# Another order of the first DMA issues in an eight-layer kernel on one core

### What does this kernel compute?

```python
x = x + jnp.tanh(g_xattn[0]) * _L0_xattn_ref(_layernorm(x), ctx_1024)   # softmax(q @ ctx.T) @ ctx
x = x + jnp.tanh(g_ffn[0]) * _L0_ffn_ref(_layernorm(x), w_gate, w_up, w_down)   # fp4-quantised weights
# then blocks 1 to 3: attention with projections, feed-forward; the last one is a mixture of experts
...
```

### What was edited?

SyncE's list begins with the identity and tile 0 of x, then come the gates, the other three tiles of the first piece, the turned context and the six small arrays of layer 1, the last seven gate segments, the second piece of x, the masks, and only then the up segments. ScalarE issues the context rows first and then six gate segments. The three first-waited arrays are now identity, tile 0 and context rows; the turned context counts with the small arrays, and step -1 of TensorE and step 0 of VectorE (tile 1) wait for the rest of the first piece.

```diff
-        def load_gate_up(eng, which, done):
-            for a, z in gate_up_segments():
-                if a // FI == which:
-                    src, q = fp4_in[which], a - which * FI
-                    ...
+        ACT_SEGMENTS = 6
+
+        def load_gate_up(eng, which, done, first=0, last=None):
+            for a, z in [c for c in gate_up_segments() if c[0] // FI == which][first:last]:
+                src, q = fp4_in[which], a - which * FI
+                ...
@@ start_tensor
-                    pe.wait_ge(ld["small"], 16 * 6)
+                    pe.wait_ge(ld["small"], 16 * 7)
...
-                    if (t + 2) % 4 == 0:
+                    if (t + 2) % 4 == 0 and t > -2:
                         pe.wait_ge(ld[f"x{(t + 2) // 4}"], 16)
+                    if t == -1:
+                        pe.wait_ge(ld["x0"], 16)
@@ start_scalar
-            load_gate_up(act, 0, ld["fp4_gate"])
+            act.dma_start(ctx1[:], ctx_r).then_inc(ld["ctx"], 16)
+            load_gate_up(act, 0, ld["fp4_gate"], last=ACT_SEGMENTS)
@@ start_vector
-                    if (t + 1) % 4 == 0:
+                    if (t + 1) % 4 == 0 and t > -1:
                         dve.wait_ge(ld[f"x{(t + 1) // 4}"], 16)
+                    if t == 0:
+                        dve.wait_ge(ld["x0"], 16)
...
                     dve.wait_ge(ld["masks"], 16 * 5)
-                    dve.wait_ge(ld["small"], 16 * 6)
+                    dve.wait_ge(ld["small"], 16 * 7)
@@ sync
-            load_x(0)
             sp.dma_start(ident[:], tables["ident"]).then_inc(ld["ctx"], 16)
-            sp.dma_start(ctxT[:], ctx_t).then_inc(ld["ctx"], 16)
-            sp.dma_start(ctx1[:], ctx_r).then_inc(ld["ctx"], 16)
+            sp.dma_start(xt(0), x_in[0:P, :]).then_inc(ld["ctx"], 16)
             sp.dma_start(small[:, 16:25], gates).then_inc(ld["gate"], 16)
-            load_gate_up(sp, 1, ld["fp4_up"])
+            sp.dma_start(x[:, D:4 * D].rearrange("p (t d) -> p t d", t=3),
+                         x_in[P:4 * P, :].rearrange("(t p) d -> p t d", p=P)).then_inc(ld["x0"], 16)
+            sp.dma_start(ctxT[:], ctx_t).then_inc(ld["small"], 16)
+            load_small(sp, 1, ("WqT", "Wk", "Wv", "qb", "bk", "bv"))
+            load_gate_up(sp, 0, ld["fp4_gate"], first=ACT_SEGMENTS)
             load_x(1)
             ... (five masks)
-            load_small(sp, 1, ("WqT", "Wk", "Wv", "qb", "bk", "bv"))
+            load_gate_up(sp, 1, ld["fp4_up"])
             sp.dma_start(scratch[2]["Wk"], attn_in[2]["Wk"]).then_inc(ld["wk2"], 16)
```

More of the change, by code:

```diff
@@ L796, in flamingo @@
         GU_SEGMENTS = len(gate_up_segments()) // 2
-        def load_gate_up(eng, which, done):
-            for a, z in gate_up_segments():
-                if a // FI == which:
-                    src, q = fp4_in[which], a - which * FI
-                    eng.dma_start(raw_gu[a % P:a % P + z - a, a // P, :],
-                                  src[q % FR:q % FR + z - a, q // FR, :]).then_inc(done, 16)
+        ACT_SEGMENTS = 6
+        def load_gate_up(eng, which, done, first=0, last=None):
+            for a, z in [c for c in gate_up_segments() if c[0] // FI == which][first:last]:
+                src, q = fp4_in[which], a - which * FI
+                eng.dma_start(raw_gu[a % P:a % P + z - a, a // P, :],
+                              src[q % FR:q % FR + z - a, q // FR, :]).then_inc(done, 16)
         def bias_vector(dve):
@@ L1792, in step @@
                     if t == 0:
-                        pe.wait_ge(ld["small"], 16 * (6 + 4))
+                        pe.wait_ge(ld["small"], 16 * (7 + 4))
                     wait(pe, s["tr_copied"], tr.n - 1)
```

### What did one profiled run look like?

The page is one execution under the profiler, slowest core; times in us unless marked ns, Lnnn a source line. Parts: engine busy times, 40 slices in busy tenths (PEclk is TensorE's granted clock), DMA queues, the critical chain, the costliest instruction groups (busy, mean ns, idle before and its releaser), DMA issues.

```text
span 1091.4 us, 19407 instructions
## 1 busy us (share of the span) xinstructions
PE 1031.6 (95%) x6368; PEld 892.3 (82%) x6368; DVE 779.8 (71%) x1779; ACT 566.7 (52%) x1545; POOL 185.3 (17%) x265
## 2 busy tenths in 40 slices
PE   4986899999999999998999998999999999999998
PEld 4754567777999978887999987999778888888887
DVE  5786879998887855458888877788674675555544
ACT  3677755533555565557766754656533334233222
POOL 2242011101112052235111110233230010000000
PEclk9999999999999999999999999999999999999999
DMA  9401010002000000000000005000032121221120
GB/s 282 115 1 42 1 12 1 0 1 78 1 1 0 1 12 2 1 1 2 1 1 0 1 1 246 1 0 1 2 89 58 60 79 49 68 77 59 54 82 30
DMA packets 30380, 41.26 MB, mean 38 GB/s; under 512 B 13615, under 2 KB 19577, under 8 KB 29414
## 3 DMA queue, kind: packets, MB, share of 16 engines
q1 hardware_dynamic: 29437, 39.63, 11.5%
q10 hardware_dynamic: 873, 0.72, 0.3%
HBM read 37.80 MB, written 2.54 MB: 37 GB/s over the span
## 4 chain that ended last, share of the span: by engine, by line
PE 50%; DVE 3%; ACT 1%; DMA 0%; issue 0%; PEldq 0%; DVEq 0%; PEld 0%; ACTq 0%; SPq 0%
PE psum L2239 17%; PE psum L2250 8%; PE psum L1535 5%; PE psum L1511 5%; PE psum L1303 3%; PE psum L1274 3%; PE psum L384 2%; PE psum L1521 1%; PE psum L1552 1%; PE psum L1285 1%; PE psum L1214 1%; ACT work L1608 1%; PE psum L2194 0%; PE psum L1544 0%; DMA work<-expert_shares 0%
## 5 line engine op out<-in xcount | busy, mean ns | idle before, releaser
L309 POOL TENSOR_TENSOR rstd<-ve,mhalf 128x1 f32<-128x1 f32 x114 | 76.1, 668 | 542.3 <-DVE ve L304 542.2
L395 ACT COPY work<-psum 128x256 f32<-128x256 f32 (+2 forms) x241 | 99.2, 438 | 117.4 <-PE psum L384 110.6
L2321 ACT CAST h_hi<-work 128x512 fp32r<-128x512 f32 x68 | 42.2, 621 | 123.1 <-DVE work L2392 94.1
L384 PE MATMUL psum<-ident,work 128*128 128x128 f32 (+2 forms) x596 | 94.2, 280 | 9.8 <-ACT zone L611 3.5
L2382 DVE TENSOR_TENSOR work<-psum,work 128x512 f32<-128x512 f32 x68 | 46.9, 690 | 75.0 <-ACT work L2313 74.9
L384 PEld LDWEIGHTS psum<-ident,work 128*128 128x128 f32 (+2 forms) x596 | 72.5, 146 | 22.2 <-DVE xT_lo L1234 3.8
L2239 PE MATMUL psum<-x_hi,ew_hi 128*128 128x512 f32 (+1 forms) x272 | 87.3, 402 | 0.2
L2239 PE MATMUL psum<-x_lo,ew_hi 128*128 128x512 f32 (+1 forms) x272 | 85.6, 396 | 0.0
L2239 PE MATMUL psum<-x_hi,ew_lo 128*128 128x512 f32 (+1 forms) x272 | 84.9, 393 | 0.0
L1608 ACT ACTIVATE work<-psum,small 128x77 f32<-128x77 f32 x256 | 80.4, 349 | 3.8 <-DVE small L1646 3.3
L1772 PE MATMUL psum<-early,work 128*128 128x352 f32 x256 | 80.0, 466 | 1.4 <-ACT zone L611 0.9
(11 more groups left out here) (293 smaller groups left out, 2770.1 us busy)
## 6 DMA issues: line engine op xcount, KB each, us to landing
work<-expert_shares SPq DMA_DIRECT2D x64, 256.0 KB, 3.1
early<-in_experts_in SPq DMA_DIRECT2D x1, 6528.0 KB, 18.9
x<-in_x_in SPq DMA_DIRECT2D x4, 512.0 KB, 7.1
early<-in_W_in SPq DMA_DIRECT2D x2, 1024.0 KB, 6.1
out_x<-x SPq DMA_DIRECT2D x3, 512.0 KB, 4.3
early<-in_Wk SPq DMA_DIRECT2D x1, 1024.0 KB, 6.4
early<-in_Wq SPq DMA_DIRECT2D x1, 1024.0 KB, 8.9
zone<-in_Wv SPq DMA_DIRECT2D x1, 1024.0 KB, 13.2
```

Of the source, the lines that this page charges most:

```text
L309: pool.tensor_tensor(rstd[:, slot:slot + 1], ve[:, slot:slot + 1], mhalf[:, 0:1], ALU.pow).then_inc(s["rstd_ready"], 1)
L384: last = pe.transpose(dst[0:rows, at:at + n], src, ident[0:n, 0:n])
L395: act.copy(dst, src).then_inc(s["tr_copied"], 1)
```

### How long did it take before?

| what | before |
|---|---|
| median of 3 runs | 1095.59 us (1094.64 to 1099.43) |
| span of the profiled execution | 1091.4 us |
| PE, DVE, ACT, POOL busy | 95%, 71%, 52%, 17% |
| first matmul starts | 8.30 us |
| loads of all, HBM read | 37.80 MB |

### What was predicted before the run?

The prediction took the first 35 us to be bound first by loads: a start 2.3 to 3.3 us earlier, 1.7 to 2.8 left at step 1, about 2.5 of 1095.6 us carried to the end, giving 1093.0 us, range 1090.8 to 1095.8.

### Faster or slower?

The edit hardly moved the run time (-0.30%).

| what | before | after |
|---|---|---|
| median of 16 runs each, taken together | 1096.03 us (1095.90 without one of 2573.15) | 1092.84 us |
| ratio, 95% interval | | 0.9970 (0.9959 to 0.9981) |
| span of the profiled execution | 1091.4 us | 1088.8 us |
| first matmul starts | 8.30 us | 4.28 us |
| VectorE's key preparation in step 1 (L638) starts | 18.76 us | 16.41 us |

The changed kernel is faster by 0.3%, some 3.3 us of 1096 (2.1 to 4.5 by the interval). The 16 runs of the changed kernel spread from 1090.38 to 1098.02 us, and the seven shortest are those with the highest granted clock (the mean clock that TensorE was given, as a share of 2.4 GHz): 0.989.

What follows compares the result with a forecast made beforehand.

Steps and rivals of the forecast that it cites:

- both waits: Start: PE and DVE wait until 8.3 us for first arrays; step 1: DVE waits until 18.76 us, 0.79 for the last small array.
- the shift would last: After step 1: stages run on dependencies and carry the shift to the end, a gain of about 2.5 us of 1095.6.
- the first work: Kernel start: needs only identity, context rows and tile 0; put at 5.0 to 6.0 us, 2.3 to 3.3 us earlier.
- interleaving and landing: Kernel start: allowance for interleaved gate segments plus a microsecond for landing, within the estimated start of 5.0 to 6.0 us.
- some half a microsecond, for the masks: Start to step 1: 2.3 to 3.3 us earlier at the start becomes 1.7 to 2.8 at the step, masks landing near 16.
- would not spoil the early start: Start, ScalarE: six issues of 0.45 us fewer free it some 2.7 us earlier, so its tanh does no harm.
- the masks near 16 us: Before step 1: masks leave after about 19 SP issues of 0.47 us, at 10 to 12 us, landing near 16 us.
- the way to a loss: First 35 us: late gate, mask and up segments lose the early start in waits and about 1.5 us more, 1097 us.
- Carried unchanged to the end: Stages after the loads: dependencies carry the shift to the end unchanged, a gain of about 2.5 us, 0.2%.

### Why was the prediction right, and where its steps were not?

The prediction was 1093.0 us, a gain of about 2.5 us, and the changed kernel took 1092.84 us, 0.9970 of the time before (0.9959 to 0.9981). It named both waits, at the start and for the small arrays, and said that the shift would last, and that was right. But two steps of the sum were off, in opposite directions, so that it came out as closely as it did was in part luck.

**Main cause.** Two waits for loads stood one behind the other: the start at 8.3 us (TensorE and VectorE waited for identity and context rows queued behind 512 KB of x) and step 1's key preparation on VectorE, which could not begin before the last small array landed, at 18.76 us. The change moves both: the first matmul starts at 4.28 us and the key preparation at 16.41 us, 2.35 us earlier. Of these, 1.85 us are VectorE coming to the step sooner (16.12 us instead of 17.97) and 0.50 us the shorter wait there (0.29 us instead of 0.79). With the three first arrays put first but the small arrays left behind the up segments and ScalarE's list left long, the start was at 4.44 us and the key preparation at 18.86 us, after 2.51 us of waiting: 1.0005 of the time before (0.9993 to 1.0017), nothing won. With the rest of the change (small arrays and masks ahead of the up segments, six gate segments on ScalarE) and the start left at 8.36 us, it began at 18.06 us: 0.9984 (0.9970 to 0.9998). Neither part carries the gain alone.

**The start, mis-sized.** The prediction put the first work at 5.0 to 6.0 us, from the bandwidth of the trace before, gate segments interleaved and a microsecond for the landing; it was at 4.28 us. The bandwidth came up sooner with the new order (282 GB/s from 2.5 to 3 us against 98), but that is the smaller part: the 0.35 MB of the three arrays are reached by the sum of the slices at 3.8 us before and at 3.4 us after, 0.4 us apart, an estimate. The rest of the miss is in what was added for interleaving and landing, for which no row was given; 4.28 us is 0.8 us behind the 3.4. Thirteen gate segments on ScalarE instead of six moved the start only to 4.42 us.

**A wait it did not name.** Between the start and step 1 the prediction took off only some half a microsecond, for the masks. In fact tiles 1 to 3 of x, split off behind tile 0, landed only before 7.98 us, and TensorE, whose program turns tile 1 before it scores tile 0, stood 3.01 us for them. Of 4.02 us, 2.10 were left at the first scores. With tile 1 loaded by itself this wait was 1.82 us and the scores started 1.10 us earlier still. The two errors nearly cancelled.

**ScalarE.** The prediction said that ScalarE, with six issues fewer, would not spoil the early start. That held, and it is no side matter: with all thirteen gate segments on ScalarE its table load came at 8.08 us instead of 3.75 and the key preparation at 17.45 us instead of 16.41, though the tiles landed nearly as before (8.10 against 7.98 us). Here it was the issuing engine's own time that counted. The Trainium skill says in "DMA: Bandwidth & Descriptors" (Issuing engines are not separate DMA queues) that loads of all engines run on the same 16 DMA engines, that spreading the issues over engines saves only the sequencer's time, and that this time is usually small beside the transfer. The trace agrees that issue time was saved, 1.04 us at this step; one issue was short here too, some 0.5 us, but thirteen in a row held ScalarE for 6.63 us.

**Masks, gate and up segments.** It expected the masks near 16 us and step 1 1.7 to 2.8 us earlier; the last mask ended a wait of 0.29 us at 16.41 us, 2.35 us earlier. Late gate, mask and up segments, feared as the way to a loss, cost little: VectorE stood 0.16 us for the gate segments at 14.09 us, and the up segments brought no wait at 28.04 us.

**"Carried unchanged to the end."** For this change nearly so: 2.35 us at 28 us, 2.45 us at the last scaling pass of the quantisation (82.14 to 79.69 us), 2.6 us in the span. The runs bear it out: at a mean granted clock of TensorE of 0.989 or more the kernel before had a median of 1093.9 us (14 of 35 further runs) and the changed one of 1091.5 us (7 of 16), 2.4 us apart. It is no rule, though: in the profiled execution with tile 1 loaded by itself, the further lead of 1.02 us was lost by 44.7 us, when TensorE's granted clock was lower in a unit that TensorE alone bounds. That execution was the longest of ten (1094.42 us); the four at 0.989 or more took 1089.54 to 1090.26 us, less than all seven of the changed kernel. Whether the lead lasts in these stays open without a trace; over all runs the ratio, 0.9966 (0.9951 to 0.9982), cannot be told from 0.9970.

### What carries over to other kernels?

Read the start of a kernel as a row of waits for loads and follow each engine to its second and third one before pricing the first: an early start is worth only what the next wait leaves, and here moving either wait alone won nothing or 0.7 us at VectorE's key preparation, both together 2.35. When a load is cut so that its first part comes sooner, price the rest of it as a wait of its own. An engine that issues loads before its first arithmetic pays for each issue (0.4 to 0.5 us for a gate segment here), so its list is part of the start.

### What did the runs show of the hardware that was not expected?

TensorE's clock moved with the schedule. In the changed kernel four matmuls of 128x77 took 0.97 us at 27.16 us, where the record gives a granted clock of 0.50 (24 to 30 us), and 0.57 us at 32.72, where it gives 1.00: the two levels of the clock (1.2 and 2.4 GHz). In the kernel before the same four took 0.97 us at 29.48 us and 0.57 at 35.56, though the record there shows 1.00 from the start to 46 us; so in this stretch the durations tell more than the record. Nor did the faster level simply come as much sooner as the work did: with tile 1 of x loaded by itself, 1.03 us ahead of the changed kernel, four matmuls of 128x256 took 1.23 us at 27.14 us, and in the changed kernel the same four took 1.99 us at 28.19.

A second stretch at the lower level came later, while TensorE was busy nearly throughout (7.74 of 8 us in the changed kernel, 8.00 with tile 1 by itself): the granted clock was 0.50 from 48 to 50 us before, 0.53 from 44 to 46 us in the changed kernel and 0.50 from 42 to 46 us with tile 1 by itself. In the changed kernel four matmuls of 128x77 took 0.97 us again at 44.90 us, behind the unit of 32 one-column matmuls (3.74 us); with tile 1 loaded by itself the stretch fell inside that unit, which then took 5.33 us. Why it began at another point of the work was not tried.

The order of the first loads also set how soon the bandwidth came up: from 2.5 to 3 us it was 94 and 98 GB/s in the two kernels whose SyncE list begins with 512 KB of x, and 267 to 299 GB/s in the four that begin with identity, tile 0 and, from ScalarE, the context rows.
